# First attention: GpSimd sums four key tiles of exponents instead of three, TensorE multiplies one sum with ones instead of a sum and a tile

**Profiler page.** The page is one execution under the profiler, slowest core; times in us unless marked ns, Lnnn a source line. Parts: engine busy times, 40 slices in busy tenths (PEclk is TensorE's granted clock), DMA queues, the critical chain, the costliest instruction groups (busy, mean ns, idle before and its releaser), DMA issues. The chain is left out here.

```text
span 2769.4 us, 34033 instructions
## 1 busy us (share of the span) xinstructions
PE 2235.7 (81%) x11600; PEld 1532.0 (55%) x11624; DVE 1512.0 (55%) x2234; ACT 1152.3 (42%) x2123; POOL 922.0 (33%) x553
## 2 busy tenths in 40 slices
PE   3888888857893668667699999999999999967672
PEld 3444545436672445444477777777777777743340
DVE  1656565634554475664255575557555755543435
ACT  2636363623422332322355555555555555531322
POOL 2424243420003120220355555555555555530101
PEclk9999999978996889888899999999999999988796
DMA  2000000010002000000311121112111111120001
GB/s 102 1 1 1 1 1 1 1 52 6 1 1 84 1 16 16 1 1 1 108 46 45 45 69 45 45 45 68 45 45 45 46 46 45 45 98 0 0 1 61
DMA packets 63213, 88.84 MB, mean 32 GB/s; under 512 B 6224, under 2 KB 41424, under 8 KB 62096
## 3 DMA queue, kind: packets, MB, share of 16 engines
q1 hardware_dynamic: 63120, 87.60, 9.4%
HBM read 75.00 MB, written 4.19 MB: 29 GB/s over the span
## 5 line engine op out<-in xcount | busy, mean ns | idle before, releaser
L1826 DVE RECIPROCAL s_inv_sums<-banks 128x512 f32<-128x512 f32 x64 | 214.8, 3356 | 343.2 <-PE banks L1939 339.8
L1700 POOL TENSOR_TENSOR s_qk_rstd<-s_mean_sq,minus_half 128x8 f32<-128x8 f32 x64 | 118.5, 1852 | 501.2 <-DVE s_mean_sq L1813 501.2
L573 DVE TENSOR_REDUCE s_neg_max<-banks 128x1 f32<-128x512 f32 x256 | 169.9, 687 | 117.6 <-PE banks L634 117.3
L1932 PE MATMUL banks<-s_probsT,s_v 128*128 128x512 f32 x512 | 230.8, 593 | 0.0
L1763 ACT ACTIVATE s_probsT<-banks,s_minus_bound,s_qk_rstd 128x512 f32<-128x512 f32 x256 | 177.0, 782 | 92.4 <-PE banks L200 88.4
L530 ACT ACTIVATE s_probsT<-banks 128x512 f32<-128x512 f32 x256 | 145.2, 599 | 107.8 <-PE banks L648 106.9
L198 PE MATMUL banks<-s_w_proj_hi,xT_hi 128*128 (+1 forms) x512 | 170.2, 332 | 2.9 <-DVE s_ctxT_lo L1874 2.9
L1932 PEld LDWEIGHTS banks<-s_probsT,s_v 128*128 128x128 f32 x512 | 97.5, 190 | 110.9 <-issue 108.2
L1734 ACT ACTIVATE s_squares<-banks 128x512 f32<-128x512 f32 x64 | 38.2, 597 | 286.6 <-PE banks L200 286.6
L1693 POOL TENSOR_TENSOR s_w_proj_lo<-s_w_proj_raw,s_w_proj_hi 128x2048 f32 (+1 forms) x33 | 152.0, 4607 | 12.7 <-ACT s_w_proj_hi L1726 12.7
L634 PE MATMUL banks<-s_kT,s_qT 96*128 96x512 f32 x256 | 123.1, 486 | 40.6 <-DVE s_neg_max L573 24.7
(11 more groups left out here) (382 smaller groups left out, 6079.0 us busy)
## 6 DMA issues: line engine op xcount, KB each, us to landing
s_w_proj_raw<-l1x_wq SPq DMA_DIRECT2D x33, 512.0 KB, 4.7
s_w_out_raw<-l1x_wo SPq DMA_DIRECT2D x33, 512.0 KB, 3.9
s_w_proj_raw<-l1x_wk SPq DMA_DIRECT2D x33, 256.0 KB, 5.0
s_w_proj_raw<-l1x_wv SPq DMA_DIRECT2D x33, 256.0 KB, 5.1
x_cur<-x_all SPq DMA_DIRECT2D x8, 1024.0 KB, 6.9
x_all<-x SPq DMA_DIRECT2D x4, 1024.0 KB, 9.2
s_ctxT<-ctxT SPq DMA_DIRECT2D x8, 512.0 KB, 5.1
out<-x_all SPq DMA_DIRECT2D x4, 1024.0 KB, 4.3
```

The costliest lines, as they stand in the source:

```text
L573: dve.tensor_reduce(nmax[:, h % 2, t, 0:1], ps.ap(s), AX.X, ALU.max, negate=True) \
L1700: pool.tensor_tensor(rs[:, j, :, :], ms[:, j, :, :], c.mhalf[:, 0:T * HP].rearrange("p (t h) -> p t h", h=HP), ALU.pow) \
L1826: dve.reciprocal(inv[:, h, :], pb.ap(("sum", h))).then_inc(pb.freed(("sum", h)), 1)
L1932: mm = pe.matmul(pb.ap(("o", h)), v[:, k, h * DX:(h + 1) * DX], probsT[:, h, k, :], start=(k == 0), stop=(k == T - 1))
```

**Starting point.**

| what | value |
| --- | --- |
| time, median of 3 (lowest to highest) | 2774.46 us (2773.37 to 2779.09) |
| the profiled execution: its time, its span | 2771.16 us, 2769.4 us |
| TensorE busy over the span | 2235.7 us, 81% |
| VectorE, ScalarE, GpSimd busy | 55%, 42%, 33% |
| granted TensorE clock, mean of the span | 0.917 |
| 60 to 260 us: TensorE, VectorE, ScalarE, GpSimd busy; clock | 168.53, 119.59, 105.02, 71.92 us; 0.97 |
| 460 to 660 us: TensorE busy; clock | 147.00 us; 0.85 |
| ones with tile 3: TensorE busy (128 records) | 17.0 us |
| GpSimd's adds in the heads, 128 of them | 81.5 and 81.7 us |

**Computes.**

```python
def _L0_attn_ref(x, W_q, W_k, W_v, W_o):      # x is 4 x 512 x 512, 16 heads of 32
    ...
    scores = jnp.einsum('bhqd,bhkd->bhqk', Qr, Kr) / HEAD_DIM ** 0.5
    weights = jax.nn.softmax(scores, axis=-1)
    out = jnp.einsum('bhqk,bhkd->bhqd', weights, V_rep)
    ...
```

**Change tried.** The step with tile 3 and ones at t = 1 is gone; the one at t = 3 starts and ends the sum alone. GpSimd adds tile 3 in a third addition, after it has waited for its exponents.

```diff
-                if 0 <= g < 4 and r == 1 and t % 2:
-                    steps.append(("o", g, t // 2, 1))
+                if 0 <= g < 4 and r == 1 and t == 3:
+                    steps.append(("o", g, 0, 1))
...
-                    p = [probsT[:, h % NPB, k, :] for k in range(3)]
+                    p = [probsT[:, h % NPB, k, :] for k in range(T)]
                     pool.tensor_tensor(c.xcur[:, h % 4, :], p[0], p[1], ALU.add)
                     pool.drain()
-                    pool.tensor_tensor(c.xcur[:, h % 4, :], c.xcur[:, h % 4, :], p[2], ALU.add).then_inc(added.sem, 1)
+                    pool.tensor_tensor(c.xcur[:, h % 4, :], c.xcur[:, h % 4, :], p[2], ALU.add)
+                    pool.drain()
+                    pool.wait_ge(*ps.released(pos, ("e", h, 3)))
+                    pool.tensor_tensor(c.xcur[:, h % 4, :], c.xcur[:, h % 4, :], p[3], ALU.add).then_inc(added.sem, 1)
...
-                        if half == 1 and k == 1:
+                        if half == 1:
                             pe.wait_ge(*added.after(b, 4 * g + 4))
...
-                                               c.xcur[:, j, :] if k else probs[:, T - 1, :], start=(k == 0), stop=(k == 1))
-                        if half == 1 and k == 1:
+                                               c.xcur[:, j, :], start=True, stop=True)
+                        if half == 1:
                             mm.then_inc(ps.filled(("o", g)), 1)
```

**Outcome.** New time over old: 1.0052, so slower.

The changed kernel took 2791.26 us (median of 6 executions, 2788.60 to 2792.57), the kernel before 2776.78 us (median of 6, 2772.34 to 2780.85). The ratio is 1.0052, with a 95% interval of 1.0039 to 1.0064. It is slower by 14.4 us (0.0052 x 2776.78), where the interval runs from 10.8 to 17.8 us.

The account below looks back on a forecast made before the run. TensorE was taken to bound the heads inside a turn, GpSimd the end of each turn's last group. 21 us lost there minus 12 us won in the other groups gave 9 us slower, 2783.5 us, between 2776 and 2791 us.

Parts of the forecast that it names:

- GpSimd has room in the first three groups: First three groups of each turn: twelve additions take about 16 of 22 to 23 us, so removed multiplications win 12 us.
- The fear that part of the gain would vanish in waits for the row maxima: Inside the groups: part of the 1.0 us per removed multiplication may vanish in row-maximum waits, making the kernel still slower.
- the last group's additions take 5.3 us more per turn than TensorE can hide: Last group of each turn: GpSimd sets the end; its longer chain loses 5.3 us per turn on average, 21 us in all.
- the wait is all the last group costs: Last group of each turn: only GpSimd's longer chain was counted, 21 us lost, and passed on to the following turn's transposes.
- The term for TensorE's clock behind the new waits: Behind the last group's waits: the sum of 21 - 12 us held no cost for a slower TensorE clock.
- the strongest way to a faster time: TensorE's clock, 0.85 between 460 and 660 us: idle stretches win back some 15 us, about 2769 us; chance of faster (over 0.2%) 0.06.

**Why the prediction was right in its direction and wrong in its size.**

The prediction was 2783.5 us, 9 us slower, in a range of 2776 to 2791 us; it came out at 2791.26 us, 14.4 us slower, 0.3 us above that range. Of the 7.8 us between the two times, 2.3 us are the kernel before itself, whose median was 2774.46 us of three executions when the prediction was made and 2776.78 us of six beside the changed kernel. The main cause of the slower time is the last group of each turn. There GpSimd may start its additions only when the third group's sums have left TensorE, and then works through four heads without a pause, while TensorE has no scores left to compute and waits: 26.5 us in four waits, against 1.0 us in one wait before. With the third addition put into that group alone, the kernel took 2806.83 us, a ratio of 1.0107, or 29.7 us slower. With the change left out of that group and kept in the other three, it took 2759.90 us, a ratio of 0.9940, or 16.7 us faster. The two together are +13.0 us.

Point by point:

- That GpSimd has room in the first three groups, so that the removed multiplication is won there: right. With the new form in these groups alone, the addition of the fourth tile delayed nothing. The size was low: 1.0 us for each of the 12, 12 us in all, against 16.7 us measured (12.5 to 20.8), or 1.4 us each. The trace shows a reason for 0.2 us of that. Before the change, the score steps next to the ones multiplication were 0.33 us apart (one ahead of it, one behind it); where score steps follow each other without it they are 0.24 us apart. From 99.52 to 101.75 us, four score steps and the ones between them took 2.23 us; four score steps without the ones take 1.06 us in the changed kernel (101.81 to 102.87 us). So a removed multiplication wins 1.17 us, which makes 14 us. The traces bear this out: from the first group's ones of turn 1 to the last ones of turn 4 the kernel before takes 456.3 us and the one with the first three groups changed 443.8 us, 12.5 us less with 11 multiplications removed in between, or 1.1 us each. The last 2.7 us of the timed gain lie within its interval and are not explained. The fear that part of the gain would vanish in waits for the row maxima did not come true: these waits are 24.6 us against 24.7 us before.
- That the last group's additions take 5.3 us more per turn than TensorE can hide, 21 us in all, and that this is passed on to the next turn: right. The distance from the third to the fourth group's ones grew from 49.2 to 70.2 us over four turns, which is 21.0 us.
- That the wait is all the last group costs: this is the step that failed. The term for TensorE's clock behind the new waits was put at nothing, so the last group was counted with 21 us against the 29.7 us measured with the last group changed alone. The traces divide it: the changed kernel is 30.8 us longer than the one with only the first three groups changed, 20.5 us of it from the third to the fourth group's ones, where the wait is, and 8.3 us on the way from there to the next turn; 2.0 us lie elsewhere. After 5.8 to 7.5 us without a matmul, TensorE's granted clock stood at 0.50, which is 1.2 GHz, and the next multiplication took 1.93 us in place of 1.07 us, the transposes behind it 1.97 us in place of 1.09 us. With the idle time filled by multiplications that nobody reads, these durations were back at 1.07 and 1.09 us at a clock of 1.00, and the ratio fell from 1.0052 to 1.0028, 6.7 us of the 14.4 us (5.1 us by the medians, 3.5 us by the two traces). The page "TensorE: Matmul & The Clock Gate" of the Trainium skill, Part 1, says that an engine without recent work is gated to 1.2 GHz and an engine at work is let up to 2.4 GHz. The trace agrees, with 0.50 from 165 to 169 us, behind the wait, and 1.00 from 173 to 177 us. The rest of the 8.3 us stays open: with the idle time filled, the clock still fell a little later, to 0.76 between 169 and 173 us, and why was not tried.
- That idle time might give clock back, the strongest way to a faster time, 2769 us: wrong in sign. The prediction hoped that the new idle stretches would win back part of a clock of 0.85 between 460 and 660 us. That clock is 0.85 in the changed kernel too, and in both kernels that have the long idle time at the end of a turn it came ahead of a low clock and not of a high one.

In sum: the loss was 8.7 us larger than forecast (29.7 against 21), the gain 4.7 us larger (16.7 against 12), so a part of the first error was hidden by the second, which is luck. That leaves 4.0 of the 5.4 us by which the forecast missed the measured difference; the rest is within the intervals. One open thing bears on all sizes by about 1 us or a little more: in the traces the changed kernel is already 1.1 us late at the first group's ones, where the clock between 60 and 80 us was 0.57 against 0.83 before. The clock there is 0.57 in the three traces of kernels with the new form in the first group and 0.83 in the two without it, one execution each, and the additions of the first group start only after it.

**What to carry to other kernels.**

Work moved from a busy engine to one with room is free only where that engine has room, and an average over the loop does not tell that: look at the last pass of each loop, where the busy engine runs out of other work and the helper's chain stands alone. There, the idle time of 5.8 to 7.5 us on TensorE cost more than itself in this kernel, because the matmuls that follow ran at the lower clock (1.93 us in place of 1.07 us for the same eight); count both. A change of this kind can be applied to the passes where it wins and left out of the last one: that form took 2759.90 us against the 2779.25 us of the kernel before.

**What the runs showed of the hardware that was not expected.**

- A wait of 5.76 us is followed by matmuls at half the clock, and one of 1.52 us, in the kernel with the idle time filled by multiplications that nobody reads, is followed by matmuls at the full clock (0.50 and 1.00 in the first 4 us). How long a wait it takes was not tried in between.
- A score matmul of 512 columns next to the ones multiplications, whose weights are 32 columns wide (128*32 in the rows), starts its successor after 0.33 us; between its own kind it is 0.24 us. A group of such multiplications cost the matmul ahead of it and the one behind it 0.1 us each.
- The clock is below 1.00 at one more place of each turn even without the long wait: shortly after the transposes of the keys, where TensorE waits for the row maxima. From 209 to 217 us it is 0.69 in the changed kernel and 0.60 in the one with the filled idle time; in the kernel before, which gets there sooner, it is 0.65 from 205 to 209 us. The cause was not isolated.
